# A fused adaptive-layer and mixture block: the transposes and logits of the last two quarters made earlier, the rows of h one per product, and the scaling loop on a transposed copy of its kernel

## The chip, the cores and the metric

The kernel runs on one core of a Trainium2 chip. The metric is the device time of one execution in microseconds (us). TensorE (PE) has two clock levels, 1.2 and 2.4 GHz; the profile gives the granted clock as a share of the higher one.

## What is computed

The input x is 128 sequences of 32 tokens with 512 channels, so 4096 rows of 512. Per sequence one of 16 matrices (32 by 32) mixes the tokens and gives h. Then, per row:

```
h     = einsum(x, W[cond])                       # mixes the 32 tokens of a sequence
lg    = rmsnorm(h) @ [W_res; W_pre; W_post].T    # 16 + 4 + 4 logits per row
H     = sinkhorn(lg[:16] / 0.1, 50 iterations)   # 4x4 doubly stochastic matrix per row
pre, post = softmax(lg[16:20]), softmax(lg[20:24])
x1    = x + mix(H, 4 streams of h) + post * ((pre . streams) @ W_branch)
w     = 4-level quantised weight + lora          # prepared once
y     = x1 @ w.T
z     = relu(y @ up)**2 @ down + (sum of top-2 gate logits of 8) * (y @ fc1 @ expert @ fc2)
out   = x1 + layernorm(z) * gamma + beta
```

## The kernel before

The 4096 rows are 32 tiles of 128 rows. A **quarter** is 8 tiles (QT = 8), a **group** 4 tiles (GT = 4); quarters are called 0 to 3 here, as in the code. The effective weight w is folded into up, gate and the routed product once, in a prologue; weights and rows of x1 are then held as a high and a low part, and each product is three matmul passes (hi by hi, lo by hi, hi by lo; `PARTS`).

Every engine has its program written out by hand with semaphores; nothing reorders it. What each does in a quarter q:

- PE (`quarter`, L679): for each group, eight **up-products** (`up`, 12 matmuls each, into the PSUM banks ub), with the gate logits after the third; then for the four tiles the **routed** product (bank rb) and the **shared** product (`shared`, 16 records on a bank sb). The two sb banks alternate, so the shared product of tile t waits for `sh_rd`, which the DVE step `add_routed` (L1270) of tile t-2 raises. Inside the last shared product of a group the **rows** of the next group, x1, are turned into bank ub (`rows`, L671).
- `layer0(q)` on PE makes, per tile, h turned (`h_T`: four 128x128 matmuls into bank tb), the rows of h (`h_rows`: one 512-wide matmul into tb) and the 24 logits (`logits`, into rb). ScalarE (ACT) evacuates each; the rows of h are also squared there, for the rms norm. In the kernel before, `layer0(0)` and `layer0(1)` run ahead of quarter 0, `layer0(2)` in quarter 0 and `layer0(3)` in quarter 1, each in front of the second routed product of the second group, as one block.
- DVE: the Sinkhorn loop as six small operations per iteration on halves of the tiles (`sink_op`: L1185 multiply, L1187 sum over j, L1189 reciprocal, L1191 multiply, L1193 sum over i, L1194 reciprocal), three iterations making one **unit**; 16 units a quarter with one iteration ahead and the kernel rescaled once (`absorb`) after the eighth. **Mixing** (L1164) adds the streams into x1, 20 operations a tile. Four units are interleaved with the mixing of tiles 4 to 7 at the head of a quarter (`early`), the rest stand between the `add_routed` steps; `ahead` mixes the first four tiles of the next quarter.
- GpSimd (POOL): the low part of the turned rows (`low_row`, L441), the branch input, the last stream of tiles 4 to 7, the norm's inverse deviation, the last adds (`finish`), and the block-diagonal matrix bd of a quarter (`diagonals`).
- ACT: relu and square after each up-product, the two parts of the rows (`parts`), the exponentials of the Sinkhorn kernel into bank kb, squares and normalisation of z.
- SP issues every DMA in its order: the stores of a quarter, the refills of x1, and `fetch(q)`, the eight tiles of x for layer0.

Ahead of quarter 0 DVE runs the whole Sinkhorn loop of quarter 0 and mixes its first four tiles; PE prepares the weights, makes `layer0(1)` and then waits for the mixed rows.

The ring `ring_bank` counts the two banks tb: product n may start once ACT has evacuated product n-2.

The PE, ACT, POOL and SP programs loop over quarters 0 and 1 (`Fori`) and are written out for 2 and 3; that of DVE is written out for all four.

Of the kernel before, what the change touches and what calls it, by code (L numbers as in the profile page):

```python
# [5 lines left out]
P = 128  # L6
D = 512
NS = 4
# [22 lines left out]
ABSORB = 8  # L31
# [14 lines left out]
def adaln_ffn(nc, x, cond, codebook, cond_w, W_res, W_pre, W_post, H_res, H_pre, H_post, gate, W_branch,  # L46
# [4 lines left out]
    with ExitStack() as ctx:  # L51
# [82 lines left out]
        condi, condf, thr = (a[:, :, :, :].rearrange("p t i j -> p (t i j)") for a in (lz, lzr, kt))  # L134
        cb = flat(lgr[:, :, :])[:, 0:NCB]
# [30 lines left out]
        kep = KB[:, 0:QT * NS * NS].rearrange("p (t i j) -> p t i j", t=QT, i=NS)  # L166

# [64 lines left out]
        SKA = 5  # L232
        L0T = 2 * QT
        YT = 2 * NG
        LOOPT = L0T + YT
        RING = 2 * L0T + YT
# [28 lines left out]
        ADV = (0, 2, 3, 0)  # L265
# [6 lines left out]
        def _(sp):  # L272
# [38 lines left out]
            def quarter(q, more, fetches):  # L311
# [4 lines left out]
                for t in range(QT):  # L316
# [6 lines left out]
                    if fetches and t == 0:  # L323
                        fetch(q + 2)
# [3 lines left out]
            with sp.Fori(0, NQ - 2) as q:  # L328
                quarter(q, True, True)
            quarter(NQ - 2, True, False)  # L330
            quarter(NQ - 1, False, False)
# [4 lines left out]
        def _(pool):  # L336
# [28 lines left out]
            def diagonals(q):  # L365
                if not isinstance(q, int) or q:
                    pool.wait_ge(lg_ps, QT * q)
# [5 lines left out]
            def inverse_rms(q, end, last):  # L373
# [3 lines left out]
                pool.wait_ge(T_ev, end - (0 if last else 2))  # L377
# [95 lines left out]
            low_rows(0, 0)  # L473
            pool.wait_ge(ld_late, 16 * 3)

            def quarter(q, par, more, prepares):
# [25 lines left out]
                if prepares:  # L502
                    diagonals(q + 2)
                for t in range(GT, QT):
                    add_beta(t)
                if prepares:
                    inverse_rms(q + 2, RING + LOOPT * (q + 1), 0)
                    inverse_rms(q + 2, RING + LOOPT * (q + 1), 1)
# [11 lines left out]
            with pool.Fori(0, NQ - 2) as q:  # L520
                quarter(q, q % 2, True, True)
            quarter(NQ - 2, (NQ - 2) % 2, True, False)
            quarter(NQ - 1, (NQ - 1) % 2, False, False)

        @block.tensor
        def _(pe):
# [41 lines left out]

            def layer0(q, ring):

                def h_T(t):
                    if t == 0:
                        pe.wait_ge(bd_ok, q + 1)
                    pe.wait_ge(ld_xin[t], 16 * (q + 1))
                    b = ring_bank(ring, 2 * t)
# [19 lines left out]
                for t in range(QT):  # L595
                    h_rows(t)
                    if t < QT - 1:
                        h_T(t + 1)
# [763 lines left out]
```

## Time and profile before

| | |
|---|---|
| time, median of 3 runs | 810.4 us (805.9 to 810.41) |
| time of the profiled execution | 807.39 us |
| its span, first to last instruction | 805.6 us |
| mean granted clock of TensorE | 0.947 |
| busy: PE, DVE, POOL, ACT | 88%, 76%, 46%, 36% of the span |

The profile is of one execution. Times in the rows are us from the span's start, a row's second number is how long the instructions of that row lasted together, and a bracket at its end gives how long the engine was idle before it and on whom it waited. From the PE rows, quarter 0 starts at 187.95 us, quarter 1 at 363.34, quarter 2 at 527.28 and quarter 3 at 664.86, and no matmul runs after 795.

### The profile page before, as it was taken

How to read it: one execution, taken by the hardware profiler on the slowest of the kernel's cores; microseconds unless marked ns; L12 is line 12 of the kernel's file. 1: busy time of each engine (PE TensorE's matmuls, PEld its weight loads, DVE VectorE, ACT ScalarE, POOL GpSimd, SP SyncE). 2: the span in 40 equal slices, each digit the busy share in tenths (PEclk: the TensorE clock that was granted, in tenths of full speed). 3: DMA queues.
4: the chain of work that ended last, by engine and by line, in shares of the span. 5: the costliest groups of instructions: out<-in, count | busy, mean ns of one | idle time of the engine just before them, and what ended most of it. 6: DMA issues, size and time to landing. Idle time of an engine off the chain costs nothing.

```text
span 805.6 us, 11719 instructions
## 1 busy us (share of the span) xinstructions
PE 711.4 (88%) x2810; PEld 469.4 (58%) x2810; DVE 615.0 (76%) x3104; ACT 289.0 (36%) x572; POOL 373.7 (46%) x466
## 2 busy tenths in 40 slices
PE   5899989117992999999988999999989999999994
PEld 3774458115751676657645767566557557656751
DVE  7898999999999979659999796889998935700000
ACT  2362335113310454435214535252145135225321
POOL 3013355028140881149247831384488269334624
PEclk9999988757996899999998999999999999999998
DMA  7302033000003010011020110120001012000001
GB/s 221 145 5 101 0 102 135 0 0 2 0 2 117 27 53 14 2 39 66 0 102 32 36 39 0 39 66 1 13 28 40 27 40 66 1 13 14 27 13 39
DMA packets 20178, 33.61 MB, mean 42 GB/s; under 512 B 3976, under 2 KB 5128, under 8 KB 20128
## 3 DMA queue, kind: packets, MB, share of 16 engines
q1 hardware_dynamic: 20128, 33.06, 12.2%
q8 instruction: 17, 0.28, 0.1%
q14 instruction: 33, 0.27, 0.1%
HBM read 24.66 MB, written 8.39 MB: 41 GB/s over the span
## 4 chain that ended last, share of the span: by engine, by line
PE 47%; DVE 30%; issue 12%; POOL 6%; ACT 2%; DVEq 1%; DMA 1%; POOLq 0%; SPq 0%; ACTq 0%
PE sb L528 19%; PE ub L528 10%; PE rb L528 10%; PE tb L528 6%; DVE uv L1194 5%; DVE red L1193 4%; DVE x L1164 4%; DVE uv L1189 4%; DVE red L1187 3%; DVE kt L1185 3%; DVE kt L1191 3%; PE ub L671 1%; POOL x1T_lo L441 1%; POOL ybr L402 1%; DVEq L1201 1%
## 5 line engine op out<-in xcount | busy, mean ns | idle before, releaser
L528 PE MATMUL sb<-dn,rT 128*128 128x512 f32 x512 | 234.1, 600 | 21.4 <-DVE z L1270 21.4
L528 PEld LDWEIGHTS sb<-dn,rT 128*128 128x128 f32 x512 | 95.9, 193 | 119.9 <-issue 93.5
L1164 DVE SCALAR_TENSOR_TENSOR x<-h,coef,x 128x128 f32<-128x128 f32 x448 | 149.5, 386 | 0.2
L363 POOL TENSOR_TENSOR held<-none 128x1 f32<-128x1 f32 x68 | 16.0, 236 | 249.7 <-ACT junk L889 165.6
L1270 DVE SCALAR_TENSOR_TENSOR z<-sb,rts 128x512 f32<-128x512 f32 x32 | 21.6, 674 | 107.5 <-issue 87.7
L1193 DVE TENSOR_REDUCE red<-kt 128x16 f32<-128x64 f32 (+1 forms) x356 | 81.8, 267 | 1.7 <-DVE kt L1191 0.3
L528 PE MATMUL ub<-x1T_hi,w_hi 128*128 128x512 f32 x256 | 72.4, 405 | 1.8 <-ACT x1T_hi L767 1.0
L441 POOL TENSOR_TENSOR x1T_lo<-hT,x1T_hi 128x512 fp32r<-128x512 f32 x32 | 46.6, 1462 | 59.2 <-ACT hT L767 59.2
L1194 DVE RECIPROCAL uv<-red 128x16 f32<-128x16 f32 (+1 forms) x356 | 71.8, 239 | 1.2
L1189 DVE RECIPROCAL uv<-red 128x16 f32<-128x16 f32 (+1 forms) x356 | 71.6, 239 | 0.0
L528 PE MATMUL ub<-x1T_hi,w_lo 128*128 128x512 f32 x256 | 69.3, 393 | 0.0
L1185 DVE TENSOR_TENSOR kt<-kb,uv 128x64 f32<-128x64 f32 (+1 forms) x356 | 65.9, 223 | 4.4 <-DVE uv L1194 2.7
L528 PE MATMUL ub<-x1T_lo,w_hi 128*128 128x512 f32 x256 | 68.7, 390 | 0.5 <-POOL x1T_lo L441 0.5
L904 ACT ACTIVATE rT<-ub 128x512 f32<-128x512 f32 x64 | 38.0, 594 | 85.1 <-PE ub L528 85.1
L930 ACT ACTIVATE rts<-rb,rw 128x512 f32<-128x512 f32 x32 | 21.9, 685 | 122.8 <-PE rb L528 122.8
L427 POOL TENSOR_TENSOR z<-z,gammab 128x512 f32<-128x512 f32 x32 | 44.3, 1384 | 46.0 <-ACT z L896 45.9
L1191 DVE TENSOR_TENSOR kt<-kb,uv 128x64 f32<-128x64 f32 (+1 forms) x356 | 65.6, 221 | 0.0
L1187 DVE TENSOR_REDUCE red<-kt 128x16 f32<-128x64 f32 (+1 forms) x356 | 64.1, 217 | 0.4 <-DVE red L1187 0.2
L528 PEld LDWEIGHTS ub<-x1T_hi,w_hi 128*128 128x128 f32 x256 | 46.6, 190 | 18.1 <-issue 3.3
L671 PE MATMUL ub<-ident,x 128*128 128x128 f32 x128 | 22.2, 302 | 37.4 <-DVE held L972 37.4
L528 PEld LDWEIGHTS ub<-x1T_hi,w_lo 128*128 128x128 f32 x256 | 48.6, 190 | 10.7
L528 PEld LDWEIGHTS ub<-x1T_lo,w_hi 128*128 128x128 f32 x256 | 47.7, 188 | 11.4 <-POOL x1T_lo L441 1.5
(196 smaller groups left out, 1237.7 us busy)
## 6 DMA issues: line engine op xcount, KB each, us to landing
xin<-in_x_dram SPq DMA_DIRECT2D x32, 256.0 KB, 4.4
x<-in_x_dram SPq DMA_DIRECT2D x32, 256.0 KB, 2.7
out_dram<-x SPq DMA_DIRECT2D x32, 256.0 KB, 2.0
dn<-in_L_ffn_up_w_dram SPq DMA_DIRECT2D x1, 2048.0 KB, 10.9
dn<-in_L_ffn_down_w_dram SPq DMA_DIRECT2D x1, 2048.0 KB, 10.6
h<-in_L_cond_weight_dram SPq DMA_DIRECT2D x1, 1024.0 KB, 8.2
z<-in_L_ffn_fc_w_dram SPq DMA_DIRECT2D x2, 512.0 KB, 8.9
rT<-in_L_cond_weights_dram SPq DMA_DIRECT2D x4, 64.0 KB, 4.9
```

What stands on the lines that cost most here:

```text
L427: pool.tensor_tensor(z[:, s, :], z[:, s, :], gammab[:, :], ALU.mult).then_inc(fin_step, 1)
L441: pool.tensor_tensor(x1T[1][:, :, s], hT[:, t % 2, :, :], x1T[0][:, :, s], ALU.subtract).then_inc(lo_ok, 1)
L528: return nc.tensor.matmul(o, lhsT=l, rhs=r, start=start, stop=stop)
L671: i = nc.tensor.transpose(UB[j % 2][:, k * P:(k + 1) * P], x1[:, g * GT + j, k * P:(k + 1) * P], ident[:, :])
L904: nc.scalar.activation(rT[:, c, :], UB[c % 2][:, :], ACT.Relu).then_inc(U_ev, 1)
L1164: v.scalar_tensor_tensor(xs, src, c, xs, ALU.mult, ALU.add).then_inc(mix, 1)
L1185: return v.tensor_tensor(kt[:, t, :, :], kep[:, t, :, :], uv[:, 1, t, :].unsqueeze(2).to_broadcast(full), ALU.mult)
L1187: return v.tensor_reduce(red[:, 0, t, :], kt[:, t, :, :], AX.X, ALU.add)
L1189: return v.reciprocal(uv[:, 0, t, :], red[:, 0, t, :])
L1191: return v.tensor_tensor(kt[:, t, :, :], kep[:, t, :, :], uv[:, 0, t, :].unsqueeze(3).to_broadcast(full), ALU.mult)
L1193: return v.tensor_reduce(red[:, 1, t, :], kt[:, t, :, :].rearrange("p t i j -> p t j i"), AX.X, ALU.add)
L1194: return v.reciprocal(uv[:, 1, t, :], red[:, 1, t, :])
```

## The change

Five things change together.

1. **Quarter 2's transposes and logits** are made ahead of quarter 0 (`logits_of(2, ...)`): five tiles after the branch, the other three between the turned rows of quarter 0's first tiles. **Quarter 3's** are made where quarter 2's whole layer0 stood, in quarter 0. Quarter 1 has none. Quarter 2's logits are kept in a part of `sel` that is no longer read (`lgr2`).
2. **The rows of h** of quarters 2 and 3 (`h_rows`) are made singly in quarters 0 and 1, behind the up-products of the second group: one behind each of the first four, two behind the sixth and two behind the eighth (`ROWS_IN`).
3. **Sinkhorn on a transposed copy.** ACT writes the exponentials twice (kep, and kepT with i and j exchanged), so the second half of an iteration multiplies kepT and its sum runs over neighbouring elements. Quarter 1 is rescaled after 6 units in place of 8.
4. **Order on DVE.** `add_routed(1)` now stands after one unit behind `add_routed(0)`, ahead of the rescaling; quarter 1 mixes all four tiles ahead before `add_routed(4)`; quarter 2 is begun with 2 units, not 3. For quarter 0's first group the low part of the rows is made by DVE (`low_row`, reading bank ub and the high part), and ACT's second copy of those rows is dropped.
5. All loops over quarters are written out. `fetch(1)` and `fetch(2)` wait per tile; `fetch(2)` stands behind the prologue's loads, `fetch(3)` behind the store of quarter 0's fourth tile. `diagonals(2)` moves ahead of quarter 0.

```diff
-ABSORB = 8
+ABSORB = (8, 6, 8, 8)
...
+        kepT = KB[:, QT * NS * NS:2 * QT * NS * NS].rearrange("p (t j i) -> p t j i", t=QT, i=NS)
...
+        AT_ROWS = (0, 1, 2, 3, YT + 2, YT + 3, YT + 6, YT + 7)
+        ROWS_IN = ((0,), (1,), (2,), (3,), (), (4, 5), (), (6, 7))
+        FILL = 6
-        ADV = (0, 2, 3, 0)
+        ADV = (0, 2, 2, 0)
...
             def fetch(q):
-                sp.wait_ge(lg_ps, QT * q)
                 for t in range(QT):
+                    if q < 3:
+                        sp.wait_ge(lg_ps, QT * (q - 1) + t + 1)
+                    else:
+                        sp.wait_ge(T_ps, RINGS[0] + AT_ROWS[t] + 1)
...
+            def logits_of(q, ring, first, end):
+                if first == 0:
+                    turned(q, ring, 0, 0)
+                for t in range(first, end):
+                    if t < QT - 1:
+                        turned(q, ring, t + 1, t + 1)
+                    logits(q, ring, t, t)
...
             branch(2 * L0T, NG, 0)
+            logits_of(2, 2 * L0T + YT, 0, FILL - 1)
...
                         if more and (g, c) == (1, BRANCH_AT):
-                            branch_T(q + 1, ring, 0)
+                            branch_T(q + 1, ring, GT if prepares else 0)
...
+                        if prepares and g == 1:
+                            for t in ROWS_IN[c]:
+                                h_rows(ring, t, AT_ROWS[t])
...
-                        if prepares and (g, j) == (1, LAYER0_AT):
-                            pe.wait_ge(gate_rd, NG * (q + 1) + 1)
-                            layer0(q + 2, ring + YT)
+                        if q == 0 and (g, j) == (1, LAYER0_AT):
+                            pe.wait_ge(gate_rd, NG + 1)
+                            logits_of(3, ring + YT + QT, 0, QT)
...
             for j in range(GT):
                 rows(0, 0, j)
-            with pe.Fori(0, NQ - 2) as q:
-                quarter(q, RING + LOOPT * q, True, True)
-            quarter(NQ - 2, RING + LOOPT * (NQ - 2), True, False)
+                if j < GT - 1:
+                    logits_of(2, 2 * L0T + YT, FILL - 1 + j, FILL + j)
+            pe.wait_ge(X_ev, GT - 1)
+            for q in range(NQ - 1):
+                quarter(q, RINGS[q], True, q < NQ - 2)
...
             def sink_kernel(q):
                 sink(q, 3, kep, lz[:, :, :, :], ACT.Exp)
+                sink(q, 3, kepT, lzT, ACT.Exp)
...
                 if k == 3:
-                    return v.tensor_tensor(kt[:, t, :, :], kep[:, t, :, :], uv[:, 0, t, :].unsqueeze(3).to_broadcast(full), ALU.mult)
+                    return v.tensor_tensor(kt[:, t, :, :], kepT[:, t, :, :], uv[:, 0, t, :].unsqueeze(2).to_broadcast(full), ALU.mult)
                 if k == 4:
-                    return v.tensor_reduce(red[:, 1, t, :], kt[:, t, :, :].rearrange("p t i j -> p t j i"), AX.X, ALU.add)
+                    return v.tensor_reduce(red[:, 1, t, :], kt[:, t, :, :], AX.X, ALU.add)
...
+            def low_row(t):
+                s = slice(t * P, (t + 1) * P)
+                dve.wait_ge(X_hi, t + 1)
+                hold()
+                v.tensor_tensor(x1T[1][:, :, s], UB[t % 2][:, :].rearrange("p (k n) -> p k n", k=KC), x1T[0][:, :, s],
+                                ALU.subtract).then_inc(X_ev, 1)
...
                 if more:
                     softmaxes(q + 1)
-                    units(q + 1, ADV[q] + GT, ABSORB - ADV[q] - GT)
-                    absorb(q + 1)
-                sinkhorn(8, 1)
-                add_routed(q, 1)
-                sinkhorn(9, 2)
+                    units(q + 1, ADV[q] + GT, 1)
+                add_routed(q, 1)
+                if more:
+                    done = ABSORB[q + 1]
+                    units(q + 1, ADV[q] + GT + 1, done - ADV[q] - GT - 1)
+                    absorb(q + 1)
+                    units(q + 1, done, 1)
                 add_routed(q, 2)
...
```

What this moves, at three places. PE ahead of quarter 0, before: behind the logits of `layer0(1)` (rb<-wT,hT) and the branch (tb<-ident,xpre and tb<-wbr,hT) come all four turnings of rows (ub<-ident,x), and then the loop.

```order
L528 MATMUL rb<-wT,hT 128x24 x4
L607 MATMUL tb<-ident,xpre 128x128 x8
L528 MATMUL tb<-wbr,hT 128x128 x8
L671 MATMUL ub<-ident,x 128x128 x16
L759 UNCONDITIONAL_BRANCH
L759 ISA
L684 ISA
L528 MATMUL ub<-x1T_hi,w_hi 128x512 x4
```

The same place now, from the fifth tile's logits of quarter 2 on (tb<-bd,xin turns h, rb<-wT,hT is the logits):

```order
L540 MATMUL tb<-bd,xin 128x128 x4
L540 MATMUL rb<-wT,hT 128x24 x4
L690 MATMUL ub<-ident,x 128x128 x4
L540 MATMUL tb<-bd,xin 128x128 x4
L540 MATMUL rb<-wT,hT 128x24 x4
L690 MATMUL ub<-ident,x 128x128 x4
L540 MATMUL tb<-bd,xin 128x128 x4
L540 MATMUL rb<-wT,hT 128x24 x4
L690 MATMUL ub<-ident,x 128x128 x4
L540 MATMUL rb<-wT,hT 128x24 x4
L690 MATMUL ub<-ident,x 128x128 x4
L540 MATMUL ub<-x1T_hi,w_hi 128x512 x4
```

Three tiles' transposes and logits now stand between the turnings of quarter 0's rows, and five ahead of them.

PE in quarter 0's second group, at its first up-products, now:

```order
L540 MATMUL ub<-x1T_hi,w_hi 128x512 x4
L540 MATMUL ub<-x1T_hi,w_lo 128x512 x4
L540 MATMUL ub<-x1T_lo,w_hi 128x512 x4
L540 MATMUL tb<-xin,bd 128x512
L540 MATMUL ub<-x1T_hi,w_hi 128x512 x4
L540 MATMUL ub<-x1T_hi,w_lo 128x512 x4
L540 MATMUL ub<-x1T_lo,w_hi 128x512 x4
L540 MATMUL tb<-xin,bd 128x512
```

Before, no tb<-xin,bd stood there; all eight were in the layer0 block behind the group's first shared product, of which only tb<-bd,xin and rb<-wT,hT are left in quarter 0, and nothing in quarter 1.

DVE ahead of quarter 0, now (x<-h,coef,x and x<-ybr,coef,x mix one tile, x1T_lo<-ub,x1T_hi is the low part):

```order
L1204 SCALAR_TENSOR_TENSOR x<-h,coef,x 128x128 x16
L1204 SCALAR_TENSOR_TENSOR x<-ybr,coef,x 128x128 x4
L1012 MEMSET held 128x1 x2
L1317 TENSOR_TENSOR x1T_lo<-ub,x1T_hi 128x4x128
L1012 MEMSET held 128x1
L1317 TENSOR_TENSOR x1T_lo<-ub,x1T_hi 128x4x128
L1012 MEMSET held 128x1
L1121 TENSOR_TENSOR lg<-lgr,rms 128x192
```

Four such low parts stand there now, one behind each of the second to fourth mixed tile and one at the end; before, the logits' first step (lg<-lgr,rms) came straight behind the fourth tile.

## Rows read from the trace of the kernel before

**Rows 1.** The page, busy us of each engine, share of the span, instructions.

```profile
PE 711.4 (88%) x2810; PEld 469.4 (58%) x2810; DVE 615.0 (76%) x3104; ACT 289.0 (36%) x572; POOL 373.7 (46%) x466
```

**Rows 2.** Busy time by stretch: length, PE, PEld, DVE, ACT, POOL, granted clock, DMA.

```profile
163.00:188.00 25.00, 4.49 (x17) 2.93 (x17) 24.56 (x89) 4.04 (x8) 9.66 (x3) 0.50 0.00 0
...
311.00:333.00 22.00, 21.40 (x145) 17.28 (x144) 17.28 (x71) 14.52 (x33) 1.87 (x3) 1.00 0.01 2
```

**Rows 3.** Timeline of PE, its waits: start, length, instructions, idle before and releaser.

```profile
261.13 2.07 PE L528 MATMUL sb<-dn,rT 128*128 128x512 f32 x2 [15.11 <-DVE z L1270]
...
425.40 2.08 PE L528 MATMUL sb<-dn,rT 128*128 128x512 f32 x2 [4.90 <-DVE z L1270]
...
450.37 1.06 PE L528 MATMUL rb<-ident,hT 16*128 16x16 f32 x8 [0.93 <-ACT hT L767]
...
585.97 1.12 PE L528 MATMUL sb<-dn,rT 128*128 128x512 f32 x2 [1.43 <-DVE z L1270]
```

**Rows 4.** Timeline of DVE, sums of a Sinkhorn iteration ahead of quarter 0.

```profile
74.59 0.34 DVE L1187 TENSOR_REDUCE red<-kt 128x16 f32<-128x64 f32 x2
...
75.40 0.43 DVE L1193 TENSOR_REDUCE red<-kt 128x16 f32<-128x64 f32 x2
...
76.29 0.34 DVE L1187 TENSOR_REDUCE red<-kt 128x16 f32<-128x64 f32 x2
```

**Rows 5.** Timeline of ACT, evacuation of the rows of h of one tile.

```profile
130.40 0.60 ACT L767 ACTIVATE h<-tb 128x512 f32<-128x512 f32 x1 [0.84 <-PE tb L528]
131.02 0.58 ACT L812 ACTIVATE tb<-tb 128x512 f32<-128x512 f32 x1
```

**Rows 6.** Timeline of DVE, mixing of quarter 0's third and fourth tile.

```profile
173.27 6.08 DVE L1164 SCALAR_TENSOR_TENSOR x<-h,coef,x 128x128 f32<-128x128 f32 x16
...
180.54 4.29 DVE L1164 SCALAR_TENSOR_TENSOR x<-h,coef,x 128x128 f32<-128x128 f32 x16
```

**Rows 7.** Timeline of POOL, the third low part of quarter 0's rows.

```profile
182.89 4.12 POOL L441 TENSOR_TENSOR x1T_lo<-hT,x1T_hi 128x512 fp32r<-128x512 f32 x1 [5.79 <-ACT hT L767]
```

**Rows 8.** The page, costliest groups: busy, mean ns of one, idle before, releaser.

```profile
L1270 DVE SCALAR_TENSOR_TENSOR z<-sb,rts 128x512 f32<-128x512 f32 x32 | 21.6, 674 | 107.5 <-issue 87.7
```

**Rows 9.** Timeline of PE, one tile of layer0(1).

```profile
129.25 1.10 PE L528 MATMUL tb<-xin,bd 128*128 128x512 f32 x2
130.19 1.05 PE L528 MATMUL tb<-bd,xin 128*128 128x128 f32 x8
131.09 0.97 PE L528 MATMUL rb<-wT,hT 128*128 128x24 f32 x8
131.90 1.10 PE L528 MATMUL tb<-xin,bd 128*128 128x512 f32 x2
```

**Rows 10.** Timeline of PE, the branch, its last work before quarter 0's first rows.

```profile
143.34 2.02 PE L528 MATMUL tb<-wbr,hT 128*128 128x128 f32 x16
```

**Rows 11.** The page, DMA issues: count, KB each, median us to landing.

```profile
xin<-in_x_dram SPq DMA_DIRECT2D x32, 256.0 KB, 4.4
```

**Rows 12.** Timeline of DVE, the first add_routed of quarter 1.

```profile
406.65 0.69 DVE L1270 SCALAR_TENSOR_TENSOR z<-sb,rts 128x512 f32<-128x512 f32 x1
```

**Rows 13.** Timeline of PE, last shared products of quarter 0's two groups.

```profile
263.00 1.06 PE L671 MATMUL ub<-ident,x 128*128 128x128 f32 x4
...
272.30 1.19 PE L528 MATMUL ub<-x1T_hi,w_hi 128*128 128x512 f32 x4
...
355.50 0.60 PE L671 MATMUL ub<-ident,x 128*128 128x128 f32 x4
...
363.34 1.18 PE L528 MATMUL ub<-x1T_hi,w_hi 128*128 128x512 f32 x4
```

**Rows 14.** Timeline of PE: end of quarter 1's, start and end of quarter 2's first up-products.

```profile
388.78 1.07 PE L528 MATMUL rb<-w_hi,x1T_hi 128*128 128x512 f32 x4
...
527.28 1.19 PE L528 MATMUL ub<-x1T_hi,w_hi 128*128 128x512 f32 x4
...
552.82 1.07 PE L528 MATMUL rb<-w_hi,x1T_hi 128*128 128x512 f32 x4
```

More of the change, by code:

```diff
@@ L309, in _, with quarter @@
             sp.dma_start(betab[:, :], beta.rearrange("(o b) -> o b", o=1).to_broadcast([P, D])).then_inc(ld_late, 16)
-            def quarter(q, more, fetches):
+            fetch(2)
+            def quarter(q, more):
                 def refill(t):
@@ L322, in quarter @@
                         refill(t)
-                    if fetches and t == 0:
-                        fetch(q + 2)
+                    if q == 0 and t == GT - 1:
+                        fetch(3)
                 if more:
                     refill(QT - 1)
[L328 to L331, printed above, removed]
+            for q in range(NQ):
+                quarter(q, q < NQ - 1)
             for t in range(QT):
@@ L518, in quarter @@
                 finish(n + 7, 7)
[L520 to L523, printed above, removed]
+            for q in range(NQ):
+                quarter(q, q % 2, q < NQ - 1, q < NQ - 2)
         @block.tensor
@@ new lines, in logits @@
+            def logits(q, ring, t, n):
+                pe.wait_ge(T_ev, ring + n + 1)
+                if t == 0 and q == 3:
+                    pe.wait_ge(rt_ok, GT + LAYER0_AT + 1)
+                elif t == 0 and q:
+                    pe.wait_ge(lg_rd, q)
+                for k in range(KC):
+                    i = mm(lgp[:, t, :], hT[:, t % 2, k, :], wT[:, k, :], k == 0, k == KC - 1)
+                i.then_inc(lg_ps, 1)
+            def layer0(q, ring):
+                turned(q, ring, 0, 0)
@@ L815, in layer0 @@
+            def layer0(q, ring):
+                turned(q, ring, 0, 0)
                 for t in range(QT):
-                    h_rows(t)
-                    if t < QT - 1:
-                        h_T(t + 1)
+                    last = t == QT - 1
+                    h_rows(q, ring, t, 2 * t + 1, (lambda: read_logits(q)) if last else None)
+                    if not last:
+                        turned(q, ring, t + 1, 2 * t + 2)
             def parts(q, g, j):
@@ L878, in _ @@
             sink_absorb(0)
-            layer0(1, L0T, 1)
+            layer0(1, L0T)
             branch_T(2 * L0T, 0)
             branch(2 * L0T, NG)
+            for t in range(FILL):
+                turned(2, 2 * L0T + YT, t, t)
             def squares(q, t):
@@ L1312, in quarter @@
                     ahead(1)
+                if q == 1:
+                    ahead(2)
+                    ahead(3)
                 add_routed(q, GT)
-                if more:
+                if more and q != 1:
                     ahead(2)
```

191 lines of the change are left out of this document (101 added, 90 removed).

## The prediction

> **What bounds the kernel now.** I read the busy shares first: PE works 88% of the span, no other engine over 76% [rows 1]. So I looked next at where PE does not work, or works at something that could lie elsewhere. The busy time by stretch shows two kinds of place. From 163 to 188 us PE is nearly idle at a granted clock of 0.50, its lower level, while DVE is full [rows 2]: PE waits for the first mixed tiles, behind the Sinkhorn loop of quarter 0. From there on PE is full, but in quarter 0 some 21.4 us of it go to the layer0 block, 311 to 333 [rows 2], and in quarter 1 as much. The timeline of PE then gives its waits inside the quarters: 15.11 us in quarter 0, 4.90 in quarter 1, 1.43 in quarter 2, each ended by the DVE step z, that is add_routed(1), which frees a bank sb; and 0.93 us for ACT's copy of the gates [rows 3]. So the end is set by DVE up to 188 us, by PE with these waits up to 795 us, and by 11 us of last adds and stores, which the change does not touch.
>
> **The front.** Each iteration's sum over i takes 0.43 us for its pair of halves, the sum over j 0.34; on the transposed copy the first becomes like the second, 0.09 us less in an iteration of 1.70 (74.59 to 76.29) [rows 4]. Over the 49 iterations that stand ahead of quarter 0 this is -4.4 us. The second exponential is in DVE's path twice, at the kernel and at the rescaling; the nearest row for it is ACT's copy of 512 elements at 0.60 us [rows 5], an upper end for one of 128 elements; nothing is the lower. I take 0.3 us each, +0.6. Mixing the third tile takes 6.08 us against 4.29 for the fourth [rows 6], 1.8 us lost beside POOL's low part of a row; that low part now runs on DVE. A DVE step with a bank and a 512-wide row as inputs takes 674 ns [rows 8]; two of the four low parts come ahead of the last mixing, +1.4 and some 0.3 for their waits. The last two run while PE makes the first up-product's hi passes. Net -0.1.
>
> The Trainium skill says (GPSIMD Engine Reference, Key points) that POOL shares its SBUF interfaces with DVE and contends with DVE instructions that have two SBUF inputs. By that rule every mixing beside a low part would be slowed, three tiles, and moving the low parts would gain an estimated 5.4 us in place of 1.8. Here the third tile bears it out, while the fourth ran at full speed beside a low part, and there POOL was the slower one, 4.12 us [rows 6, 7]. I keep 1.8.
>
> PE's new work in the front is eight transposes (0.90 us each) and eight times four logits matmuls (0.81 us, both by the starts of one tile's rows) [rows 9]: 13.7 us at full clock, 27.4 at the lower one. From the end of the branch, at 145.4 [rows 10], to the first mixed tile, near 164 in the new run, the five tiles put there fit at either clock to within 1 us, and the other three stand in gaps of over 5 us between mixed tiles. So I cost it at nothing; without this cover it would be up to +13.7. fetch(2) stands in SP's queue behind the prologue's loads; a tile of x lands in 4.4 us [rows 11], so it is in time. diagonals(2) holds up nobody on POOL. Front: -4.4 +0.6 -0.1 = **-3.9**.
>
> **Quarter 0.** The wait of 15.11 us goes: add_routed(1) stood behind twelve iterations, a rescaling and three more; now behind three. In quarter 1 add_routed(0) comes at 406.65, 43.3 us after the quarter's start at 363.34 [rows 12, 13]; quarter 0's is alike. A softmax and one unit of 4.8 us put add_routed(1) at +49.5, and PE wants the bank at +57 (420.5 in quarter 1) [rows 3]. What was behind it moves later; the next that PE wants is add_routed(4), at +126 by my count on DVE, wanted at +140. With the wait goes the slow clock behind it: two matmuls that take 1.12 us when not held long take 2.07 [rows 3], and from the first turned rows to the next up-product PE needs 9.30 us (263.00 to 272.30) against 7.84 (355.50 to 363.34) [rows 13]: -2.4. The layer0 block, eight tiles at 2.65 us, falls to eight transposes and logits at 1.71: -7.5. Its eight rows of h at 0.94 us each [rows 9] come back in the up phase: +7.5. ACT evacuates a row of h in two steps of 0.60 and 0.58 us [rows 5] and an accumulator read; an up-product leaves room for it behind relu and square, and PE has two banks tb, so I add 1 us of waiting (between 0 and 5, as if half the rows waited for both steps). The longer phase gives POOL time ahead of the gates' copy: the 0.93 us [rows 3] goes. Quarter 0: -15.1 -2.4 -7.5 +7.5 +1 -0.9 = **-17.4**. fetch(3) issues when the fourth tile is stored, by my count 31 us into the up phase; first wanted at 44, it lands in 4.4.
>
> **Quarter 1.** Its layer0 block of 21.2 us goes whole, the rows of h come in at +7.5 and +1. The wait of 4.90 us goes, with 2.4 of slow clock (its two matmuls take 2.08) and 0.93 [rows 3]. DVE is now the tight one: routing is done near +88, three units (14.5), the coefficients (2) and four tiles mixed ahead follow, 5.5 each when not slowed (7.27 between the starts of the third and fourth, less 1.8) [rows 6], so add_routed(4) ends near +127; PE, with so much less to do, wants it near +125.5. What is late next is that step: +1.5. Quarter 1: -21.2 +8.5 -7.3 -0.9 +1.5 = **-19.4**.
>
> **Quarter 2** loses its wait, **-1.4** [rows 3]. Quarter 3 and the tail stay.
>
> **Straight code.** The loops are written out. Quarter 2 is straight code already: its first eight up-products take 25.54 us (527.28 to 552.82), those of quarter 1, in the loop, 25.44 (363.34 to 388.78) [rows 13, 14]. I cost it at nothing.
>
> **Sum.** -3.9 -17.4 -19.4 -1.4 = -42.1 us. The profiled execution took 807.4 us, 1.8 more than its span, and lies 0.4% under the median of the runs, 810.4, between their two levels of 805.9 and 810.4. 807.4 - 42.1 = **765 us**, 5.2% less. With the bounds above (second exponential 0 to 1.2, rows of h 0 to 5 a quarter, low parts 0 to 5.4 less, front work partly uncovered) this case reaches from 756 to 775.
>
> **Rivals.**
>
> *DVE becomes the bound of quarter 1* (0.14). For it: DVE has no margin there, and mixing beside POOL can cost 1.8 us a tile [rows 6]; four interleaved and four ahead tiles, all slowed, give 14 us. Then add_routed(4) holds PE 14 us longer, while quarter 0 has 14 us of margin at that step: 765 + 14 = 779 us. Against: POOL is nearly idle while tiles are mixed ahead, 1.87 us in 311 to 333 [rows 2].
>
> *The front's new work is not hidden* (0.06). If fetches land late or bank tb's turns make PE late for the last turned rows, transposes and logits lie on the path: 765 + 13.7 = 779 us. Against: some 18 us ahead of the first rows are free [rows 10], and 20 of the 25 us behind them [rows 2].
>
> *The change does not take the waits away* (0.02). If add_routed(1) is held by something else (the product in its bank, or rts), the 15.11 and 4.90 us with their 4.8 us of slow clock stay: 765 + 25 = 790 us. Against: these waits end on DVE's own step [rows 3].
>
> *Straight code has to be fetched* (0.03, slower than before). Place: PE, ACT, POOL and SP in quarter 1, which was the loop's second turn, and quarter 0. To end over 815 us, fetching would have to cost 50 us in the 300 us of these two quarters, a sixth of their time; by the 0.10 us in 25.4 [rows 14] it costs 1.2. So quarter 2 speaks against it by a factor of forty; what is left is that the quarters now follow one another with no held code at all.
>
> The Trainium skill's rule beside this (Advanced Engine Details and Errata, ISA Cache) is that an engine's instruction cache holds a few lines of 256 instructions each, so that code run once has to be loaded line by line. It would put a cost on every such line; quarter 2 shows none.
>
> **Numbers.** The forecast's own case has 0.75, 756 to 775 us. The two rivals at 779 bring the range to 781; some 0.15 is left out on its two sides, the last two rivals in it. Range **755 to 781**. A measurement of this kernel can tell about 1% from no change, so 802 to 818 us is the same. Faster by over 1%: 0.95, as all cases but the last lie under 802; within 1%: 0.02; slower: 0.03.
>
> **What would show it.** PE's first up-product starts near 184 us; quarter 0 lasts about 158 us (175.4 before), quarter 1 144.5 (163.9), quarter 2 136 (137.6), quarter 3 130. Both sums of an iteration take the same time. PE has no wait over 2 us for the step z in quarters 0 and 2, and one of 1 to 2 us in quarter 1 at the seventh shared product. Layer0's place holds 14 us in quarter 0 and nothing in quarter 1, and the second group's up phase takes about 35 us, not 29. The forecast is wrong if PE waits behind the rows of h by more than 5 us a quarter, if the wait for z only moves to add_routed(4) or (5), or if the first up-product starts after 188.

## The result and the profile after

The changed kernel takes **774.2 us** (median of four executions, 768.8 to 775.9) against 808.9 for the kernel before on the same chip: a ratio of **0.956, 95% interval 0.950 to 0.962**. The forecast was 765 us in a range of 755 to 781. The profiled execution took 775.9 us, so it lies 11 us over the sum that was made, and the account below says where these 11 us are.

The page of the changed kernel, its first lines and TensorE's granted clock in 40 slices of 19.4 us:

```profile
span 774.2 us, 11236 instructions
PE 720.7 (93%) x2810; PEld 478.2 (62%) x2810; DVE 605.4 (78%) x3113; ACT 290.2 (37%) x576; POOL 360.6 (47%) x462
...
PEclk9998988975999999999999997999999999999998
```

PE went from 88% to 93% of a shorter span [rows 1]. The slices with 5 to 7 are the prologue and the wait for the first rows; one more 7 is new, near 480 us.

The timeline of PE after (start, length, engine, line, operation, out<-in, shape, instructions, idle before and what ended it), at the first up-product of quarters 0 to 3 and of quarter 0's second group (256.04), the end of that group's up phase (290.36), and its larger waits in quarters 0 and 1:

```profile
188.42 2.05 PE L540 MATMUL ub<-x1T_hi,w_hi 128*128 128x512 f32 x4 [0.73 <-issue]
...
256.04 1.19 PE L540 MATMUL ub<-x1T_hi,w_hi 128*128 128x512 f32 x4
...
290.36 1.50 PE L540 MATMUL rb<-w_hi,x1T_hi 128*128 128x512 f32 x4
...
315.46 1.16 PE L540 MATMUL rb<-w_hi,x1T_hi 128*128 128x512 f32 x4 [0.51 <-ACT lgr L791]
316.46 1.84 PE L540 MATMUL rb<-w_lo,x1T_hi 128*128 128x512 f32 x4
318.10 1.91 PE L540 MATMUL rb<-w_hi,x1T_lo 128*128 128x512 f32 x4
...
347.77 1.19 PE L540 MATMUL ub<-x1T_hi,w_hi 128*128 128x512 f32 x4
...
472.88 3.16 PE L540 MATMUL sb<-dn,rT 128*128 128x512 f32 x4 [2.58 <-DVE z L1310]
477.74 2.08 PE L540 MATMUL rb<-w_hi,x1T_hi 128*128 128x512 f32 x4 [1.70 <-ACT rts L965]
479.61 1.91 PE L540 MATMUL rb<-w_lo,x1T_hi 128*128 128x512 f32 x4
...
497.17 1.19 PE L540 MATMUL ub<-x1T_hi,w_hi 128*128 128x512 f32 x4
...
633.43 1.19 PE L540 MATMUL ub<-x1T_hi,w_hi 128*128 128x512 f32 x4
```

The waits of 15.11, 4.90 and 1.43 us for z [rows 3] are gone; one of 2.58 us is left, at the seventh shared product of quarter 1, and behind it one of 1.70 us for rts that was not forecast. The differences of these starts are the stages:

| stage | before | forecast | after | after less forecast |
|---|---|---|---|---|
| up to the first up-product | 187.95 | 184 | 188.4 | +4.4 |
| quarter 0 | 175.4 | 158 | 159.35 | +1.3 |
| quarter 1 | 163.9 | 144.5 | 149.4 | +4.9 |
| quarter 2 | 137.6 | 136 | 136.3 | +0.3 |

Quarter 3 and the tail are as before. The four differences sum to the 11 us.

**The front gained nothing in this execution.** DVE's timeline after at the rescaling, with POOL's beside it, and the same step of the kernel before:

```profile
113.17 0.06 DVE L1012 MEMSET held<- 128x1 f32 x1
117.54 1.31 DVE L1174 TENSOR_TENSOR lz<-lz,lns 128x128 f32<-128x128 f32 x1 [4.31 <-ACT lns L875]
118.89 2.03 DVE L1177 TENSOR_TENSOR lz<-lz,lns 128x128 f32<-128x128 f32 x1
...
121.61 0.06 DVE L1012 MEMSET held<- 128x1 f32 x1 [0.53 <-ACT kb L875]
```

```profile
117.44 1.26 POOL L446 TENSOR_TENSOR w_lo<-rT,w_hi 128x512 fp32r<-128x512 f32 x1 [0.45 <-ACT w_hi L791]
...
118.86 1.91 POOL L414 TENSOR_TENSOR xpre<-h,coef 128x1024 f32<-128x1024 f32 x1
```

```profile
115.72 0.29 DVE L1134 TENSOR_TENSOR lz<-lz,lns 128x128 f32<-128x128 f32 x1 [0.32 <-ACT lns L851]
116.04 1.88 DVE L1137 TENSOR_TENSOR lz<-lz,lns 128x128 f32<-128x128 f32 x1
```

The iterations did become quicker, as forecast [rows 4]. But DVE now comes to the rescaling at 113.2 and ACT's logarithm is only there at 117.5: in ACT's program it stands behind all copies of the prepared weights, and these follow PE. DVE's two steps on lz, now later, also fall fully beside POOL's work: 1.31 and 2.03 us, where the kernel before had 0.29 and 1.88.

### The profile page after: what moved, and what is told of

It is laid out like the page before. It is cut to its first block, busy times and chain, and to the rows that moved or that the text cites. A ratio compares the mean times of both kernels' runs of the same rounds, so it can differ in the third digit from the quotient of the medians.

```text
span 774.2 us, 11236 instructions
## 1 busy us (share of the span) xinstructions
PE 720.7 (93%) x2810; PEld 478.2 (62%) x2810; DVE 605.4 (78%) x3113; ACT 290.2 (37%) x576; POOL 360.6 (47%) x462
## 4 chain that ended last, share of the span: by engine, by line
PE 59%; DVE 23%; issue 10%; POOL 4%; ACT 2%; DVEq 1%; DMA 0%; POOLq 0%
PE sb L540 24%; PE ub L540 19%; PE rb L540 12%; DVE x L1204 6%; PE tb L540 2%; DVE uv L1229 2%; DVE uv L1234 2%; DVE red L1233 2%; DVE red L1227 2%; DVE kt L1225 2%; DVE kt L1231 2%; PE ub L690 1%; POOL z L439 1%; POOL lnr L428 1%; DVE lz L1177 1%
## 5 line engine op out<-in xcount | busy, mean ns | idle before, releaser
L540 PE MATMUL sb<-dn,rT 128*128 128x512 f32 x512 | 231.2, 596 | 2.6 <-DVE z L1310 2.6
L373 POOL TENSOR_TENSOR held<-none 128x1 f32<-128x1 f32 x68 | 14.3, 210 | 262.3 <-ACT junk L919 183.4
L540 PE MATMUL ub<-x1T_hi,w_hi 128*128 128x512 f32 x256 | 75.0, 415 | 1.5 <-ACT rT L934 0.8
L540 PE MATMUL ub<-x1T_lo,w_hi 128*128 128x512 f32 x256 | 70.4, 398 | 0.0
L965 ACT ACTIVATE rts<-rb,rw 128x512 f32<-128x512 f32 x32 | 21.9, 686 | 120.7 <-PE rb L540 119.0
L1233 DVE TENSOR_REDUCE red<-kt 128x16 f32<-128x64 f32 (+1 forms) x356 | 64.2, 216 | 1.9 <-DVE kt L1231 0.3
L1227 DVE TENSOR_REDUCE red<-kt 128x16 f32<-128x64 f32 (+1 forms) x356 | 63.7, 216 | 0.0
L439 POOL TENSOR_TENSOR z<-z,gammab 128x512 f32<-128x512 f32 x32 | 41.6, 1299 | 34.5 <-ACT z L926 34.3
L453 POOL TENSOR_TENSOR x1T_lo<-hT,x1T_hi 128x512 fp32r<-128x512 f32 x28 | 35.7, 1279 | 30.7 <-ACT hT L791 30.6
L540 PEld LDWEIGHTS tb<-bd,xin 128*128 128x128 f32 x256 | 37.0, 217 | 17.2 <-issue 11.4
```

Of the source, the lines that this page charges most:

```text
L439: pool.tensor_tensor(z[:, s, :], z[:, s, :], gammab[:, :], ALU.mult).then_inc(fin_step, 1)
L453: pool.tensor_tensor(x1T[1][:, :, s], hT[:, t % 2, :, :], x1T[0][:, :, s], ALU.subtract).then_inc(lo_ok, 1)
L540: return nc.tensor.matmul(o, lhsT=l, rhs=r, start=start, stop=stop)
L965: nc.scalar.activation(rts[:, t % 2, :], RB[:, :], ACT.Copy, scale=rw[:, g, j:j + 1]).then_inc(rt_ok, 1)
L1227: return v.tensor_reduce(red[:, 0, t, :], kt[:, t, :, :], AX.X, ALU.add)
L1233: return v.tensor_reduce(red[:, 1, t, :], kt[:, t, :, :], AX.X, ALU.add)
```

## The experiments

Their times are compared with the kernel before on the same chip, by the ratio. One thing belongs ahead of them: the front differs between executions of the same code, with TensorE's granted clock. At 100 to 110 us this is 0.75 in the profiled execution of the changed kernel and 0.83 in that of the kernel before. It is 1.00 in that of experiment 6, whose front is the changed kernel's: there the wait for the logarithm is 1.83 us, not 4.31, and the first up-product starts at 185.14. It is 1.00 in experiment 1 as well, whose front is that of the kernel before: 187.26. So at the upper level the front did gain, 2.1 us. Fronts are compared below with their clocks beside them; what is read from a quarter's length hardly depends on this.

**1. VectorE's order alone, in the kernel before.**

```
-                    units(q + 1, ADV[q] + GT, ABSORB - ADV[q] - GT)
-                    absorb(q + 1)
-                sinkhorn(8, 1)
+                    units(q + 1, ADV[q] + GT, 1)
                 add_routed(q, 1)
+                if more:
+                    done = ABSORB[q + 1]
+                    units(q + 1, ADV[q] + GT + 1, done - ADV[q] - GT - 1)
+                    absorb(q + 1)
...
```

> The kernel before with one thing of the change: VectorE's order in a quarter (add_routed(1) behind one group of iterations, not behind four and a rescaling; the rescaling of the second quarter's matrix after six groups), with ScalarE's part of the rescaling one step later. No transposes or rows are moved, the loops stay. Theory 1 (the waits of 15.1, 4.9 and 1.4 us hang on that order alone, with 4.8 us of lower clock behind them): no wait for z over 2 us in the three quarters, 25 to 27 us less, 782 to 784. Theory 2 (PE without these waits meets the next late step, add_routed(4), since layer0 still lies in front of it in both quarters): a wait of 5 to 10 us at the seventh shared product, 789 to 795.

Measured: 785.4 us, ratio 0.975 (0.970 to 0.979). Quarters 0 to 2 take 160.7, 156.6 and 137.7 us; the only wait for z is 1.2 us, at the last shared product of quarter 2. Theory 1 holds as to the waits; the gain is less than its 25 to 27 us, 20.9 by the medians on one chip (806.35 and 785.44). By the profiled spans the order alone gives 22 of the 31 us.

**2. The old order in the changed kernel**, with ScalarE's rescaling one step earlier and after eight groups again.

> The changed kernel with VectorE's old order in a quarter: add_routed(1) behind four groups of iterations, the rescaling and one more, ScalarE's part one step earlier, the rescaling always after eight groups. Moves and transposed copy stay. Theory 1 (the wait for add_routed(1) depends on this order, not on where layer0 lies, and nothing behind it gives the time back): waits of about 14 us in the first and 4 to 6 us in the second quarter return, with the lower clock behind them, 15 to 18 us more in the first quarter; VectorE's later steps wait less in the second, so 787 to 794. Theory 2 (PE's new slack in the quarters swallows the wait): under 780.

Measured: 795.2 us, ratio 0.983 (0.980 to 0.986), a microsecond outside theory 1's range. PE's timeline, first two waits for z:

```profile
257.66 2.08 PE L540 MATMUL sb<-dn,rT 128*128 128x512 f32 x2 [13.93 <-DVE z L1310]
...
419.44 2.08 PE L540 MATMUL sb<-dn,rT 128*128 128x512 f32 x2 [4.03 <-DVE z L1310]
```

They are those of [rows 3], hardly smaller. Quarter 0 takes 173.2 us, 14 more than with the new order; nothing behind it gives that back.

**3. The strided sum in the changed kernel**: one exponential each time, `kep` in place of `kepT`.

> The changed kernel without the transposed copy of the Sinkhorn kernel: one exponential each time, the second sum strided as in the kernel before (0.43 us for the pair, not 0.33). Theory 1 (only the iterations behind the first rescaling shorten the front, 24 of 49 at 0.09 us each, and the second exponentials cost 0.3 to 0.6 us): the wait at the rescaling shrinks from 4.3 to about 2 us, the first up-product starts 1.5 to 2.2 us later, the second quarter, where VectorE is behind, gets 1 to 2 us longer, and the time is 776 to 779. Theory 2 (all 49 iterations lie on the path, as the prediction had it): 4 us later in the front alone, 778 or more, with the second quarter's share up to 781. Theory 3 (the copy buys nothing): 773 to 775.

Measured: 781.6 us, ratio 0.968 (0.965 to 0.972), about the time of theory 2, but not by its way. The first up-product starts at 186.53, with a wait of 0.32 us at the rescaling and a clock of 1.00 at 100 to 110 us; the fronts of experiments 2 and 6, with the copy and at the same clock, end at 184.97 and 185.14. So the copy is worth 1.4 to 1.6 us in the front, near theory 1. Most of the loss is in the quarters, 163.3, 150.7 and 137.6 us: +4.0, +1.3 and +1.3, and no theory had that of quarter 0. PE's timeline shows what holds it:

```profile
331.58 1.19 PE L540 MATMUL rb<-w_hi,x1T_hi 128*128 128x512 f32 x4 [3.17 <-ACT rts L963]
...
477.13 3.78 PE L540 MATMUL sb<-dn,rT 128*128 128x512 f32 x4 [4.75 <-DVE z L1308]
```

With the waits of [rows 3] gone, DVE has no margin in quarters 0 and 1. There the quicker iterations pay; the prediction counted them only in the front.

**4. Order and transposed copy in the kernel before, nothing moved.**

> The kernel before with VectorE's new order in a quarter and the transposed copy of the Sinkhorn kernel, without any transposes, logits or rows moved. The order alone gave 785.4; the order and the moves without the copy 781.6; all three 774.2. Theory 1 (copy and moves need each other: with the layer0 block in its old place PE sets the quarters alone, so quicker iterations buy nothing there; with the block gone VectorE sets them, so the moves buy nothing without quicker iterations): quarters of 160 to 161, 156 to 157 and 136 to 138 as with the order alone, only the front moves, by -3 to +1, and the time is 782 to 786. Theory 2 (the two are worth the same apart as together): 7 us under the order alone, 777 to 779.

Measured: 782.7 us, ratio 0.968 (0.964 to 0.972). Quarters 0 to 2: 159.8, 156.6 and 135.5 us. Quarter 1, the one that the moves shorten, gains nothing from the copy alone, as theory 1 has it; quarter 2 gains 2.2 us, half a microsecond more than it allowed. The front gains 2.1 us over that of experiment 1, both at a clock of 1.00 at 100 to 110 us; PE's timelines, first of experiment 1, then of this one:

```profile
187.26 2.07 PE L528 MATMUL ub<-x1T_hi,w_hi 128*128 128x512 f32 x4 [0.77 <-ACT x1T_hi L767]
```

```profile
185.21 2.07 PE L530 MATMUL ub<-x1T_hi,w_hi 128*128 128x512 f32 x4 [0.77 <-ACT x1T_hi L769]
```

The sums of quarters 0 to 2 put the four versions side by side:

| quarters 0 to 2, us | layer0 in its old place | moved |
|---|---|---|
| new order, strided sum | 455.0 | 451.6 |
| new order, transposed copy | 451.9 | 445.0 |

The moves, with the written-out loops and DVE's low parts, are worth 3.4 us without the copy and 6.9 with it. The whole times agree with that, but their intervals are too wide to show it alone.

**5. add_routed(4) first in quarter 1.**

```
-                if q == 1:
-                    ahead(2)
-                    ahead(3)
                 add_routed(q, GT)
-                if more and q != 1:
+                if more:
                     ahead(2)
```

> The changed kernel with add_routed(4) ahead of the third and fourth mixed tile in the second quarter too, as in the first. Theory 1 (add_routed(4) alone holds PE there: 2.58 us, then 1.70 us for rts and 2.6 us at the lower clock behind them): both waits go, the second quarter is 5 to 7 us shorter, 767 to 769 us. Theory 2 (VectorE is behind by its whole work up to the sums of quarter 3, and ScalarE's copy rts stands behind the exponentials that need these sums): the 2.58 us go, but the wait for rts grows to 3 to 4.5 us and the time stays within 1.5 us of 774.

Measured: 773.6 us, ratio 0.957 (0.953 to 0.962); quarter 1 takes 149.4 us, as without the edit. PE's timeline:

```profile
477.72 2.07 PE L540 MATMUL rb<-w_hi,x1T_hi 128*128 128x512 f32 x4 [5.78 <-ACT rts L965]
```

The wait for z went and came back as one for rts that ends at the same time. Theory 2, though with a longer wait than it said: ACT's rts stands behind the exponentials of quarter 3's first sums, and these are ready when DVE has mixed four tiles ahead, whatever add_routed(4) does.

**6. The first sums of quarter 3 ahead of the third mixed tile.**

```
-                if q == 1:
-                    ahead(2)
-                    ahead(3)
                 add_routed(q, GT)
                 if more and q != 1:
...
                     first_sums(q + 2)
                     iterations(q + 2, 0, 1)
+                if q == 1:
+                    ahead(2)
                 add_routed(q, GT + 1)
+                if q == 1:
+                    ahead(3)
```

> The changed kernel with another order on VectorE at the end of the second quarter: add_routed(4), then the logits and first sums of the fourth quarter, then the third mixed tile, add_routed(5), the fourth mixed tile. (Moving add_routed(4) alone did nothing: the wait for z became a wait of 5.78 us for rts, which on ScalarE stands behind the exponentials of these sums.) Theory 1 (the first sums of the fourth quarter are what PE really waits for): both waits in the second quarter fall under 1 us, the lower clock behind them goes too, the quarter shortens from 149.4 to 143 to 145 and the time from 774 to 768 to 770. Theory 2 (VectorE's whole work up to there is too much; whichever step comes last holds PE): a wait of 2 us or more appears at the next shared products or at the rows of the third quarter, and the time stays within 2 us of 774.

Measured: 767.0 us, ratio 0.951 (0.946 to 0.955). Quarter 1 takes 140.6 us, with no wait in its second half: theory 1, shorter than it said. Part of it is given back at once. DVE's work has become no less, and its last two steps z of quarter 1 now start at 486.69 and 487.25, behind the start of quarter 2 at 484.76; ACT's squares of z wait for them, and its relu, rT, stands behind these. The timeline of PE in quarter 2 has

```profile
493.06 1.71 PE L540 MATMUL ub<-x1T_hi,w_hi 128*128 128x512 f32 x4 [2.51 <-ACT rT L934]
494.56 1.91 PE L540 MATMUL ub<-x1T_hi,w_lo 128*128 128x512 f32 x4
```

and that quarter takes 139.3 us, not 136.3. What the 140.6 says of the changed kernel is read from the busy time by stretch (length, busy PE, PEld, DVE, ACT and POOL with their instructions, granted clock, DMA share, GB/s), first of the changed kernel, then of this one at the same place:

```profile
466.00:472.00 6.00, 4.30 (x16) 2.64 (x14) 5.88 (x24) 0.00 (x0) 0.00 (x0) 1.00 0.00 0
472.00:478.00 6.00, 3.42 (x5) 1.10 (x6) 5.40 (x24) 2.67 (x8) 0.66 (x3) 0.63 0.00 0
478.00:484.00 6.00, 6.00 (x14) 4.36 (x15) 6.00 (x44) 2.57 (x6) 4.11 (x8) 0.52 0.12 45
```

```profile
463.00:469.00 6.00, 6.00 (x23) 3.94 (x22) 6.00 (x30) 1.39 (x2) 1.66 (x4) 1.00 0.00 0
469.00:475.00 6.00, 6.00 (x20) 3.46 (x19) 5.91 (x20) 2.41 (x5) 4.70 (x7) 1.00 0.12 45
475.00:481.00 6.00, 6.00 (x22) 3.03 (x21) 5.96 (x39) 2.17 (x4) 5.68 (x4) 1.00 0.21 80
```

So DVE's lateness costs quarter 1 of the changed kernel 8.8 us: 4.3 of waits, and 4.5 in the products behind them, at the lower clock. In the time of the run 3.0 of it are lost again in quarter 2.

**7. ScalarE's part of the first rescaling taken out from behind the weight copies.**

```
-ABSORB = (8, 6, 8, 8)
+ABSORB = (7, 6, 8, 8)
...
                 copy(o, product).then_inc(P_ev, 1)
+                if n == 2 * KC:
+                    sink_absorb_ln(0)
+                if n == 2 * KC + 1:
+                    sink_absorb_exp(0)
-            sink_absorb(0)
```

> The changed kernel with the first quarter's rescaling after 7 groups of iterations, not 8, and with ScalarE's three steps for it taken out from behind the last weight copies: the logarithm behind the gate weights' copy, the two exponentials behind the copy after that. Theory 1 (the quicker iterations are lost at the rescaling, where VectorE waits 4.31 us for ScalarE, which still copies weights): the wait falls under 1 us, the two steps on lz lie where they do now or earlier, the first up-product starts 4 to 6 us earlier, near 183, and the time falls by 4 to 6 us, to 768 to 770 against 774. Theory 2 (PE's weight preparation at the lower clock sets the front's end, by layer0 and branch of the second quarter, and the wait only shows it): the first up-product stays at 187 to 189 and the time within 1 us.

Measured: 767.7 us, ratio 0.952 (0.948 to 0.955). The first up-product starts at 183.33, 5.1 us earlier: theory 1, 0.3 us under its range in time, and the clock at 100 to 110 us was as low (0.74) as in the changed kernel's profile. Against the front at 1.00 (185.14) it is 1.8 us. The front is also not all of the time: of the 8.6 us between the two profiled executions 4.0 lie in quarters 0 to 2, and why these became shorter is not shown. DVE's timeline:

```profile
108.31 0.29 DVE L1183 TENSOR_TENSOR lz<-lz,lns 128x128 f32<-128x128 f32 x1 [0.32 <-ACT lns L875]
108.64 0.29 DVE L1186 TENSOR_TENSOR lz<-lz,lns 128x128 f32<-128x128 f32 x1
...
111.98 0.22 DVE L1234 TENSOR_TENSOR kt<-kb,uv 128x64 f32<-128x64 f32 x1 [2.88 <-issue]
```

The wait is 0.32 us, the two steps take 0.29 each with POOL idle beside them, and 2.88 us are still left: ACT's two exponentials, put behind one copy too many, run at 111.33 to 111.94.

**8. The same with the strided sum**, one exponential each time.

> The kernel whose rescaling of the first quarter no longer waits for ScalarE, with the strided sum of the kernel before. Theory 1 (with that wait gone VectorE alone sets the front, so all 49 iterations count, at 0.09 us each, less the second exponentials): the first up-product starts 3.5 to 4.5 us later than with the transposed copy, near 187 against 183.3. Theory 2 (the front is set by PE and ScalarE all the same): within 1 us of 183.3. For the quarters both expect what the strided sum did before, 4 us more in the first and about 1.3 in each of the next two, so 777 to 779 by theory 1 and 773 to 775 by theory 2.

Measured: 778.3 us, ratio 0.962 (0.957 to 0.967). The first up-product starts at 184.06, within 1 us of 183.33, as theory 2 said, and the time is that of theory 1, because the quarters lost more than expected (163.0, 150.2 and 137.8 us, against 158.4, 146.8 and 135.7). Theory 2's reason is not shown by it, since the two fronts differ in more than the sum: the clock at 100 to 110 us is 1.00 here and was 0.74. The wait for the exponentials is 0.37 us and not 2.88, as DVE comes to the rescaling 0.9 us later, ACT's exponential starts 1.3 us earlier (110.03, not 111.33), behind copies that follow PE, and one in place of two is 0.3 us less. Where nothing is waited for, the price of the strided sum shows. DVE's timelines from the rescaling to the first mixed tile, of this kernel and of the last one below, 27 iterations in both:

```profile
110.35 0.22 DVE L1232 TENSOR_TENSOR kt<-kb,uv 128x64 f32<-128x64 f32 x1 [0.37 <-issue]
...
159.21 0.35 DVE L1211 SCALAR_TENSOR_TENSOR x<-h,coef,x 128x128 f32<-128x128 f32 x1
```

```profile
110.03 0.22 DVE L1231 TENSOR_TENSOR kt<-kb,uv 128x64 f32<-128x64 f32 x1 [0.51 <-issue]
...
156.56 0.35 DVE L1210 SCALAR_TENSOR_TENSOR x<-h,coef,x 128x128 f32<-128x128 f32 x1
```

48.86 against 46.53 us, 0.09 us an iteration: the term of the prediction, to the second digit.

**9. Quarter 3's transposes and logits between the products of a shared step.**

```
...
-                            logits_of(3, ring + YT + QT, 0, QT)
+                            shared(g, j, lambda c: [logits_of(3, ring + YT + QT, n, n + 1) for n in AT_LOGITS[c]])
+                            routed(g, j)
+                            continue
```

> The changed kernel with the transposes and logits of the fourth quarter spread between the products of a shared step (512 columns each) of the first quarter, not in one block of 15.06 us, and the routed product that followed the block put behind that step. Theory 1 (the clock falls behind the block since PE does only narrow products there): the granted clock stays at 1.00, the product for rb takes 1.1 us at each of its three parts, not 1.8 to 1.9, the wait of 0.51 us for the logits' copy goes, and the first quarter shortens by 1.5 to 3 us. Theory 2 (the fall is one of those that come at about that time whatever PE does): the same 1.7 us are lost somewhere within the next 10 us, and the quarter stays within 1 us. In the sum over the run this is at the edge of what can be told, so the trace decides.

Measured: 773.0 us, ratio 0.955 (0.949 to 0.962); quarter 0 takes 159.2 us, as before the edit. The stretch 314 to 320 us, of the changed kernel and of this one:

```profile
314.00:320.00 6.00, 5.49 (x21) 4.47 (x22) 5.91 (x25) 0.33 (x1) 0.00 (x0) 0.72 0.01 3
```

```profile
314.00:320.00 6.00, 6.00 (x46) 5.25 (x45) 5.91 (x25) 1.79 (x3) 0.00 (x0) 1.00 0.01 3
```

The clock stays at its upper level, as theory 1 said, and the product's second and third parts take 1.1 us. But the quarter is not shorter, since two routed products now follow each other on one bank: waits of 0.78 and 0.98 us for rts take the place of what was saved.

**10. Three edits together**: 6, 9, and 7 with all of ScalarE's steps behind the gate weights' copy.

> Three edits together on the changed kernel: the first quarter's rescaling after 7 groups, with all three steps of ScalarE behind the gate weights' copy; the second quarter's order with the first sums ahead of the third mixed tile; the fourth quarter's transposes and logits between the products of a shared step. If each gives what its own trace says (front 5 to 8, second quarter 4 to 6, first quarter 1.5 to 3), the first up-product starts near 181 and the time is 757 to 763. If the front's earlier start only makes VectorE later in the quarters, or the lower clock comes back at other places, 765 to 769.

Measured: **761.6 us, ratio 0.943 (0.939 to 0.947)**, better than the changed kernel's 0.950 to 0.962. The first up-product starts at 181.40; quarters 0 to 2 take 158.1, 140.6 and 137.5 us. Front and quarter 1 gave what their traces said. Quarter 0's microsecond lies in its first group (66.5 us against 67.6), not in the spread transposes and logits.

## Why the prediction was right, and where it was not

**The waits for z** (-15.1, -4.9, -1.4, and the low clock behind them): right, and the largest part. Experiments 1 and 2 show that the first two hang on VectorE's order, in either kernel; the third is taken up under quarter 2.

**The front** (-3.9): this step failed; it measured +0.5. The quicker iterations are worth their 0.09 us each (experiment 8), an estimated 4.2 us in all, but I took the 49 iterations as one path. The first 25 run against PE's weight preparation, whose copies on ACT stand ahead of the logarithm. What was saved, 4.2 us, became a longer wait, 4.31 in place of 0.32, and the two steps on lz took 1.2 us more. The second exponential costs 0.3 at the rescaling, as taken. DVE's low parts were sized too high: the third mixing gains its 1.8 us, and the stretch from the first mixing to the first up-product is 0.8 us shorter, not 0.1. Together -4.2 +4.0 +1.2 +0.3 -0.8 = +0.5. One of the prediction's own signs of being wrong, a first up-product after 188, came up with it, at 188.42. At a clock of 1.00 at 100 to 110 us the wait is 1.67 us (experiment 4) to 1.83 us (experiment 6), and the front gains 2.1 us, still only half of what was counted. Experiment 7 takes the wait away and gets 5.1 us at the lower clock.

The steps on lz bear on the rule of the Trainium skill (GPSIMD Engine Reference, Key points) that POOL contends with DVE instructions that have two SBUF inputs. They have two: 1.31 and 2.03 us beside POOL, 0.29 each in experiment 7, where POOL is idle. The trace agrees here, and the third mixing of [rows 6], 6.08 us before, takes 4.29 now that the low part beside it is DVE's own.

**Quarter 0** (-17.4, measured -16.0): five sizes were off. PE's timeline of the second group before, then after, gives three of them:

```profile
303.77 7.03 PE L528 MATMUL sb<-dn,rT 128*128 128x512 f32 x16
310.64 1.05 PE L528 MATMUL tb<-bd,xin 128*128 128x128 f32 x8
...
332.56 1.17 PE L528 MATMUL rb<-w_hi,x1T_hi 128*128 128x512 f32 x4 [0.60 <-ACT lgr L767]
...
335.41 7.03 PE L528 MATMUL sb<-dn,rT 128*128 128x512 f32 x16
```

```profile
293.54 7.03 PE L540 MATMUL sb<-dn,rT 128*128 128x512 f32 x16
300.40 1.95 PE L540 MATMUL tb<-bd,xin 128*128 128x128 f32 x16
...
319.80 7.10 PE L540 MATMUL sb<-dn,rT 128*128 128x512 f32 x16
```

From its first up-product to its first shared product the group takes 37.5 us (256.04 to 293.54), 31.5 before (272.30 to 303.77). That is 6.0 more, where the rows of h with their waiting and the gates' wait were counted as 7.6: the gates' wait is gone as forecast, but no row waits, and one costs 0.87 us. The block takes 15.06 us with its wait for the logits, 21.92 before with its own: 6.9 less, not 7.5. The products behind it run at the lower clock, 4.34 us in place of 2.85. The first group's up phase is longer at the lower clock at its start, 27.45 us against 26.35, and behind it the group is 17.8 us shorter, not 17.5. -1.6 +0.6 +1.5 +1.1 -0.3 = +1.3.

**Quarter 1** (-19.4, measured -14.5): the step "what is late next is that step: +1.5" had the right place, the seventh shared product, and the wrong size. It measured 8.8 (experiment 6). PE wants the bank at +122.5 us, not +125.5, and has it at +125.1: 2.58 us. What that wait hid was the rts behind the exponentials, 1.70, and the low clock behind both, 4.5. So 7.3 us too little. The up phase, with 6.1 us in place of 7.6 as in quarter 0, and the block, 21.9 us with its wait and not 21.2, hide a part; -0.2 us is small terms: +7.3 -1.5 -0.7 -0.2 = +4.9. This is the first rival, DVE as the bound of quarter 1, in a smaller size than its 14 us, and by DVE's order of work, not by slowed mixing: the four tiles mixed ahead take 4.29 us each.

**Quarter 2** (-1.4, measured -1.3): the number is right, its reason only in part. With the order alone the wait of 1.43 us goes, but one of 1.23 comes up at the last shared product and the quarter stays at 137.7 us (experiment 1). It is with the copy that it falls to 135.5 (experiment 4), and in the changed kernel it is 137.6 without the copy (experiment 3). The prediction did not count the copy there, so this number is in part luck.

**The straight code**: right. Written out, eight up-products of quarter 1 take 25.50 us, in the loop 25.44 [rows 13, 14]. The Trainium skill (Advanced Engine Details and Errata, ISA Cache) gives an engine's instruction cache a few lines of 256 instructions each. A cost of loading them, which the rival took from that, shows in no stretch here.

**The front's new work** is hidden, as said; PE waits 10.21 us ahead of the first rows. Not seen at all in the prediction was that the copy and the moves need each other in the quarters (experiments 3 and 4). That the time came inside the range is owed in part to the copy's gain there, 6.6 us, making up for what the front did not give.

## What to carry to other kernels

A saving on an engine counts only up to its next meeting with another engine: split a loop's gain at each semaphore inside it, and ask which side came last there. Once the large waits are gone the engine with 78% can hold the one with 93%, and one in-order queue (here rts behind the exponentials of a later quarter) turns one late step into a second wait; add the low clock behind a wait to its price, which here doubled it. Moving add_routed(4) alone moved the wait, not the time: look for the step that ends last behind it.

## What the hardware showed unexpectedly

- The granted clock fell to 0.72 in 314 to 320 us although PE had been busy but for 0.51 us: for 15 us it had done transposes of 128 columns and logits of 24. With the same work between products of 512 columns (experiments 9 and 10) it stayed at 1.00. In the kernel before, where a 512-column row of h stood between them, it also stayed at 1.00 [rows 2]. But the block alone does not decide it: the profiled executions of experiments 3, 5, 6, 7 and 8 show slow products behind it like the changed kernel's, while in experiment 2, with the same block and the same wait, the clock is 1.00 and the products behind it are not slowed. What makes the difference stays open.

```profile
327.51 1.16 PE L540 MATMUL rb<-w_hi,x1T_hi 128*128 128x512 f32 x4 [0.51 <-ACT lgr L791]
328.52 1.08 PE L540 MATMUL rb<-w_lo,x1T_hi 128*128 128x512 f32 x4
329.43 1.07 PE L540 MATMUL rb<-w_hi,x1T_lo 128*128 128x512 f32 x4
```

- Executions of the changed kernel differ by up to 7 us, with the mean granted clock: 768.8 us at 0.966 and 775.9 at 0.951. A part of that is seen in the prologue, where the same code had 0.75 or 1.00 at 100 to 110 us. Why one execution has the one and another the other stays open.
